# A four-stage graph network: n's h-products made beside the edge sums, whole index lists, and an add and a normalisation moved

### What does this kernel compute?

```python
# layer 0, attention and feed-forward
scores = sum(q[src] * k[dst]) / sqrt(D) + edge_attr @ eW + eb     # softmax over the edges of one dst
x = layer_norm(x + segment_sum(v[src] * attn, dst) @ oW + ob)
x = layer_norm(x + gelu(layer_norm(x @ f1W + f1b)) @ f2W + f2b)
# layer 1
out = fts @ W_l.T + segment_mean(fts[v], u) @ W_r.T               # then divided by its norm
# layer 2, gated: three times
m = h @ weight[i]; agg = segment_sum(m[src], dst)
r = sigmoid(agg @ w_ir.T + h @ w_hr.T + b_r);  z = sigmoid(agg @ w_iz.T + h @ w_hz.T + b_z)
n = tanh(agg @ w_in.T + b_in + r * (h @ w_hn.T + b_hn))
h = (1 - z) * n + z * h
# layer 3
out = concat([x, segment_mean(x[src], dst)]) @ weight
```

### Which lines change?

In gated layers two and three the h-product of n for the 49 tiles with in-edges is made in the first half: its h is loaded, multiplied, given its bias by ScalarE and stored to memory (`nh`); the second half loads it back in place of the product. The turn of h (the four transposes), its stores and the layer norm of layer three come one step later, in all three gated layers, with more buffers. The gathers of attention and of gated layers two and three are issued up to two tiles ahead. In attention the edges of a tile are ordered in blocks, so that the transposes write and the output product reads contiguous columns, and the output is stored in rows of 512 bytes. The feed-forward pass loads its index list whole, GpSimd issues a tile's gathers at the head of its step, the sum of rows and x moves from GpSimd to VectorE, and the normalisation becomes a scalar_tensor_tensor.

```diff
 class SegmentSums: def gather(self, pool, t):
-        wait(pool, self.summed, t.n - 3)
+        wait(pool, self.summed, t.n - 3 if self.carries else t.n - 1)
 def gated_layer(...):
-        d, hn = (f.sb(s, [P, 2, SUPER]) for s in ("d", "hn"))
-        outs = 6 if final else 2
+        hns = 2 if final else 4
+        d, hn = f.sb("d", [P, 2, SUPER]), f.sb("hn", [P, hns, SUPER])
+        outs = 5 if final else 2
...
+                    if e.n < HT:
+                        wait_alone(sp, early_made, e.n - 3)
+                        sp.dma_start(early[:, e.slot4, :], ht_in[e.n]).then_inc(early_loaded[e.slot4], 16)
...
+                        if t.has:
+                            wait_alone(sp, early_made, HT)
+                            wait_alone(sp, nh_stored[t.m % 2], 16 * (t.m // 2 + 1))
+                            wait_alone(sp, n1_done, t.n - 3)
+                            sp.dma_start(early[:, t.m % 4, :], g["nh"][t.m]).then_inc(early_loaded[t.m % 4], 16)
...
         @block.tensor
...
-                    wait(pe, n1_done, t.n)
-                    gate(ps_nh, 2, t, nh_made, True, False)
+                    if initial or not t.has:
+                        wait(pe, n1_done, t.n)
+                        gate(ps_nh, 2, t, nh_made, True, False)
...
-                if t := item_at(2):
+                if t := item_at(3):
                     wait(pe, h_done, t.n + 1)
                     wait(pe, out_done, t.n)
...
+                if not initial and (e := edges_at(2)) and e.n < HT:
+                    wait(pe, early_loaded[e.slot4], 16 * (e.u4 + 1))
+                    wait(pe, early_done, e.n)
+                    nc.tensor.matmul(ps_ni[:, :], whh[:, 2 * D:3 * D], early[:, e.slot4, :], start=True,
+                                     stop=True).then_inc(early_made, 1)
                 if e := edges_at(0):
                     sums.sum(pe, e)
...
         @block.vector
...
+                    else:
+                        wait(dve, early_loaded[t.m % 4], 16 * ((HT - t.m % 4 + 3) // 4 + t.m // 4 + 1))
+                        nc.vector.tensor_tensor(n1[:, t.slot, :], early[:, t.m % 4, :], r[:, t.slot, :],
+                                                ALU.mult).then_inc(n1_done, 1)
...
         @block.scalar
...
+                if not initial and (e := edges_at(2)) and e.n < HT:
+                    wait(act, early_made, e.n + 1)
+                    wait(act, nh_stored[e.slot], 16 * e.u)
+                    nc.scalar.activation(nh_out[:, e.slot, :], ps_ni[:, :], ACT.Identity,
+                                         bias=b_hh[:, 2:3]).then_inc(early_done, 1)
+                    wait(act, early_done, e.n + 1)
+                    act.dma_start(g["nh"][e.n], nh_out[:, e.slot, :]).then_inc(nh_stored[e.slot], 16)
 def attention_pass(...):
-                                 nm_tile(g["by_dst"], t)).then_inc(idx_loaded[t.slot4], 16)
+                                 g["edge_blocks"][t.n]).then_inc(idx_loaded[t.slot4], 16)
...
-                    wait(pool, rows_turned, t.n - 3)
+                    wait(pool, rows_turned, t.n - 1)
...
-                        nc.tensor.transpose(edge_columns(ps_send[:, :])[:, j, :], send[:, t.slot4, j, :], ...)
+                        nc.tensor.transpose(ps_send[:, j * P:(j + 1) * P], send[:, t.slot4, j, :], ...)
...
-                        last = nc.tensor.matmul(ps_out[:, j * D:(j + 1) * D], edge_columns(att[:, t.slot, :])[:, j, :],
+                        last = nc.tensor.matmul(ps_out[:, j * D:(j + 1) * D], att[:, t.slot, j * P:(j + 1) * P],
...
-                    act.dma_start(nm_tile(g["att_sums"], t), out[:, t.slot, :]).then_inc(stored[t.slot], 16)
+                    act.dma_start(part_tile(g["att_sums"], t.n, 0, D),
+                                  out[:, t.slot, :].rearrange("p (j d) -> p j d", j=J)).then_inc(stored[t.slot], 16)
 def ffn_pass(...):
+            sp.dma_start(idx[:, :, :], whole_list(g["ptr_dst"])).then_inc(idx_loaded, 16)
...
-                    wait_alone(sp, gathered[t.slot4], 64 * t.u4)
-                    sp.dma_start(idx[:, t.slot4, :], list_tile(g["ptr_dst"], t)).then_inc(idx_loaded[t.slot4], 16)
...
         @block.gpsimd
...
-                if t := tile_at(2):
-                    nc.gpsimd.tensor_tensor(flat(a[:, t.slot4, :, :]), flat(rows[:, t.slot4, :, :]),
-                                            flat(x[:, t.slot4, :, :]), ALU.add).then_inc(a_done, 1)
...
         @block.vector
...
-                        last = nc.vector.tensor_scalar(xh[:, t.slot4, j, :], a[:, t.slot4, j, :],
-                                                       mv[:, root_slot(t, LN1), LN1, j, 0:1], inverse(t, LN1)[:, j:j + 1],
-                                                       ALU.subtract, ALU.mult)
+                        last = nc.vector.scalar_tensor_tensor(
+                            xh[:, t.slot4, j, :], a[:, t.slot4, j, :], mv[:, root_slot(t, LN1), LN1, j, 0:1],
+                            inverse(t, LN1)[:, j:j + 1].broadcast_to([P, D]), ALU.subtract, ALU.mult)
...
+                if t := tile_at(2):
+                    nc.vector.tensor_tensor(flat(a[:, t.slot4, :, :]), flat(rows[:, t.slot4, :, :]),
+                                            flat(x[:, t.slot4, :, :]), ALU.add).then_inc(a_done, 1)
```

More of the change, by code:

```diff
@@ L372, in gated_layer @@
         ht_loaded = f.sems("ht_loaded", 4)
-        stored, ht_stored = f.sems("stored"), f.sems("ht_stored")
+        stored, ht_stored = f.sems("stored"), f.sems("ht_stored", 4)
         r_made, z_made, nh_made, ni_made, h_turned = (
@@ L378, in gated_layer @@
                                "h_done", "out_done"))
+        if not initial:
+            early = f.sb("early", [P, 4, SUPER])
+            nh_out = f.sb("nh_out", [P, 2, SUPER])
+            early_loaded, nh_stored = f.sems("early_loaded", 4), f.sems("nh_stored")
+            early_made, early_done = f.sem("early_made"), f.sem("early_done")
         if initial:
@@ L415, in step @@
                     sums.store_hots(sp, e)
-                if final and (t := item_at(5)) and t.has:
+                if final and (t := item_at(6)) and t.has:
                     wait(sp, stored[t.m % 2], 16 * (t.m // 2 + 1))
@@ L420, in step @@
                                  ).then_inc(back_loaded[t.m % 4], 16)
-            over_items(5 if final else 0, step)
+            over_items(6 if final else 0, step)
             if initial:
@@ L431, in step @@
             def step(edges_at, item_at):
-                if final and (t := item_at(5)):
+                if final and (t := item_at(6)):
                     ln.rstd(nc, pool, t, y_done)
@@ L435, in step @@
                     sums.gather(pool, e)
-                if final and (t := item_at(6)) and t.has:
+                if final and (t := item_at(7)) and t.has:
                     wait(pool, ids_made, 1)
@@ L444, in step @@
                             in_=back_x[:, t.m % 4, j, :], in_offset=None).then_inc(back_scattered[t.m % 4], 16)
-            over_items(6, step)
+            over_items(7 if final else 0, step)
             if final:
@@ L484, in step @@
                         last = nc.tensor.transpose(ps_out[:, j * D:(j + 1) * D],
-                                                   hn[:, t.slot, j * P:(j + 1) * P], g["ident"][:, :])
+                                                   hn[:, t.n % hns, j * P:(j + 1) * P], g["ident"][:, :])
                     last.then_inc(h_turned, 1)
@@ L496, in step @@
                     last.then_inc(h0_turned, 1)
+                if not initial and (e := edges_at(2)) and e.n < HT:
[3 more added lines that the diff above has]
+                                     stop=True).then_inc(early_made, 1)
                 if e := edges_at(0):
                     sums.sum(pe, e)
-            over_items(2, step)
+            over_items(3, step)
         @block.vector
@@ L521, in step @@
                     wait(dve, d2_done, t.n + 1)
-                    wait(dve, h_turned, t.n - 1)
+                    wait(dve, h_turned, t.n + 1 - hns)
                     if not final:
-                        wait(dve, ht_stored[t.slot], 16 * t.u)
-                    nc.vector.tensor_tensor(hn[:, t.slot, :], d[:, t.slot, :], n3[:, t.slot, :],
+                        wait(dve, ht_stored[t.slot4], 16 * t.u4)
+                    nc.vector.tensor_tensor(hn[:, t.n % hns, :], d[:, t.slot, :], n3[:, t.slot, :],
                                             ALU.add).then_inc(h_done, 1)
@@ L529, in step @@
                     wait(dve, n_done, t.n - 1)
-                    wait(dve, nh_made, t.n + 1)
                     wait(dve, r_done, t.n + 1)
-                    nc.vector.scalar_tensor_tensor(n1[:, t.slot, :], ps_nh[:, :], b_hh[:, 2:3], r[:, t.slot, :],
-                                                   ALU.add, ALU.mult).then_inc(n1_done, 1)
-                if final and (t := item_at(5)):
+                    if initial or not t.has:
```

(63 more changed lines are left out.)

### Where does the old version spend its time?

How to read it: one execution, slowest core, us unless ns; L and a number is a source line. 1 busy time by engine, 2 the same in 40 slices (tenths; PEclk the granted TensorE clock), 3 DMA queues, 4 the chain that set the end, 5 groups by cost and what they waited for, 6 DMA issues and landing times. The chain is left out here.

```text
span 6027.0 us, 75672 instructions
## 1 busy us (share of the span) xinstructions
PE 4279.1 (71%) x16190; PEld 2524.1 (42%) x16190; DVE 4070.7 (68%) x13522; ACT 2924.8 (49%) x6388; POOL 3629.7 (60%) x3234
## 2 busy tenths in 40 slices
PE   6577759999997556546665679967996669836643
PEld 3244434444443333334443445534443334336643
DVE  6576659999997444457775676557665889836633
ACT  0466637777775010146665345534443446536643
POOL 4676558888885888735555660056104757855355
PEclk8788869999998777778887899988998899977877
DMA  6233323333332444456665675457545667757621
GB/s 214 66 85 80 73 70 99 99 99 99 99 99 78 62 62 63 54 141 196 193 190 162 185 211 146 131 160 214 164 141 147 176 159 211 197 162 227 183 78 54
DMA packets 767598, 802.43 MB, mean 133 GB/s; under 512 B 139632, under 2 KB 527800, under 8 KB 767018
## 3 DMA queue, kind: packets, MB, share of 16 engines
q1 hardware_dynamic: 405354, 393.44, 23.5%
q0 software_dynamic: 117504, 209.42, 15.0%
q10 hardware_dynamic: 244288, 194.72, 9.7%
HBM read 445.32 MB, written 351.92 MB: 132 GB/s over the span
## 5 line engine op out<-in xcount | busy, mean ns | idle before, releaser
L462 PE MATMUL gate_bank<-gate_ht,gate_whh 128*128 128x512 f32 x1764 | 874.6, 618 | 32.5 <-DVE gate_n L532 22.2
L925 POOL DMA_INDIRECT xh<-mean_xh,mean_pos_all x392 | 378.0, 964 | 349.0 <-DVE mean_xh L1027 158.9
L462 PEld LDWEIGHTS gate_bank<-gate_ht,gate_whh 128*128 128x128 f32 x1764 | 341.3, 202 | 413.0 <-issue 381.6
L2053 PE MATMUL back_ps_sums<-back_same,back_rows 128*128 128x512 f32 x400 | 289.5, 890 | 285.7 <-DMA back_rows<-x_a,back_idx 285.7
L151 POOL DMA_INDIRECT ffn_rows<-att_sums,ffn_idx x392 | 409.0, 1043 | 114.8 <-issue 106.3
L289 POOL DMA_INDIRECT gate_rows<-h_a,by_pos x200 | 195.8, 979 | 433.3 <-POOLq L117 327.3
L1494 PE MATMUL ffn_ps_f<-ffn_hg,ffn_f 128*128 128x512 f32 x784 | 407.1, 616 | 46.4 <-ACT ffn_hg L1671 46.4
L458 PE MATMUL gate_bank<-by_rank,gate_win 128*128 128x512 f32 x882 | 435.1, 593 | 0.0
L1487 PE MATMUL ffn_ps_u<-ffn_xs_t,ffn_up_w 128*128 128x512 f32 x784 | 387.2, 596 | 1.1 <-issue 1.1
L583 ACT ACTIVATE gate_z<-gate_bank,gate_b_rz 128x512 f32<-128x512 f32 x294 | 201.5, 686 | 351.0 <-PE gate_bank L462 221.0
L2034 POOL DMA_INDIRECT back<-back_out,back_dest x200 | 324.3, 1621 | 68.0 <-issue 60.1
(11 more groups left out here) (270 smaller groups left out, 11984.1 us busy)
## 6 DMA issues: line engine op xcount, KB each, us to landing
mean_x<-x_a SPq DMA_DIRECT2D x196, 256.0 KB
back<-blank ACTq DMA_DIRECT2D x99, 264.0 KB, 4.6
mean_rows<-back SPq DMA_DIRECT2D x98, 264.0 KB
hp<-mean_xh SPq DMA_DIRECT2D x98, 264.0 KB
gate_x<-xh SPq DMA_DIRECT2D x98, 264.0 KB
gate_hot<-hot_rows SPq DMA_DIRECT2D x100, 256.0 KB
ffn_x<-in_x_in SPq DMA_DIRECT2D x98, 256.0 KB
ffn_xr<-in_x_in SPq DMA_DIRECT2D x98, 256.0 KB
```

Of the source, the lines that this page charges most:

```text
L462: last = nc.tensor.matmul(bank_[:, :], whh[:, c * D:(c + 1) * D], ht[:, t.slot4, :], start=not inputs, stop=True)
L925: nc.gpsimd.indirect_dma_start(out=g["xh"][:, :], out_offset=bass.IndirectOffsetOnAxis(ap=pos_all[:, t.n, j:j + 1], axis=0), in_=xh[:, t.n ...
L2053: last = nc.tensor.matmul(ps_sums[t.slot][:, :], rows[:, t.slot4, j, :], same[:, t.slot, j, :], start=j == 0, stop=j == J - 1)
```

### How fast was the old version?

| what | value |
|---|---|
| median of 3 runs | 6024.28 us (6012.01 to 6027.09) |
| profiled execution: its own time, its span | 6028.9 us, 6027.0 us |
| busy over the span: TensorE, VectorE, ScalarE, GpSimd | 71%, 68%, 49%, 60% |
| attention, 118 to 735 us: TensorE, VectorE, GpSimd busy | 424.0, 373.0, 420.6 of 617 us, clock 0.81 |
| feed-forward, start of a tile's store of y: three in a row | 1502.32, 1513.07 us, and 10.75 us before and after |
| gated layer three, first half, 4563 to 4935 us | TensorE 229.0, VectorE 293.1, GpSimd 255.0 of 372 us; DMA share 0.62, 169 GB/s |
| the node positions of the first mean layer, one whole-list load | issued at 2587.9 us, first read at 2633.8 us |
| DMA in all | 802.43 MB, 767598 packets |

### What was expected?

It took GpSimd and VectorE as nearly full in feed-forward, TensorE in layer two's second half, and transfers or VectorE in the first halves: 6024 - 63 - 68 + 48 - 12, about 5929 us; predicted 5930, range 5850 to 6000.

### Did it help?

The kernel now needs 2.6% less time.

The changed kernel takes 5863.74 us (median of 4 runs, 5849.05 to 5870.19). The ratio to the kernel before is 0.9736, with a 95% interval of 0.9713 to 0.9759. Its profiled execution has a span of 5868.4 us, 158.6 us less than before.

What follows compares the result with a forecast made beforehand.

Steps and rivals of the forecast that it cites:

- Feed-forward, forecast 63 us gained: Feed-forward pass: 0.9 us a tile, 88 us, gained, less 25 us for loading the whole index list at the start.
- The step that failed put TensorE next: Feed-forward pass: TensorE, 967 us busy, is the next bound at 9.9 us a tile, so 0.9 us a tile gained.
- The 25 us charged for the whole index list: Start of the feed-forward pass: loading the whole index list at once was expected to cost 25 us.
- The other list, first read 46 us after its issue: An index-list load first used 46 us after its issue, cited when charging 25 us in the feed-forward pass.
- VectorE gets 1.9 us back: Feed-forward normalisation: four tensor_scalars at 816 ns become scalar_tensor_tensors at 339 ns; net 1.2 us after the sum's 0.69.
- Layer two, forecast 38 us gained in the second half and 35 lost in the first: Gated layer two: one TensorE product of six goes, with the later turn, 38 us gained; added transfers lose 35 us.
- The cap on the DMA share, 0.87: Layer two's first half: about 300 us of DMA at a share of 0.87 makes the half take 345 us.
- the price of the 256 KB: Gated first halves: 256 KB more each way costs about 1.7 us of DMA a tile, for a 6.2 us step.
- The rival by which the first halves could move no more than 201 GB/s: Gated first halves stay at 201 GB/s, lose about 200 us instead of 48, total about 6080 us; no chance of its own.
- Layer three, forecast 30 us gained in the second half and 13 lost in the first: Gated layer three: 30 us less in the second half; first half, bound by VectorE with more room, loses 13 us.
- the step that failed named VectorE, TensorE and DMA: Layer three's second half: VectorE, TensorE and DMA share the load, and 30 us less was expected.
- Attention and the later turn, forecast 12 us: Attention and the later turn of h in layer one were expected to bring perhaps 12 us together.

### Why was the prediction right on the total and wrong in its parts?

The forecast was 5930 us, faster with a chance of 0.88, between 5850 and 6000 us. The time was 5863.74 us, near the low end. The main cause is one: **GpSimd's in-order queue set the period of the feed-forward pass, and the change took a 1.26 us sum off it.** The pass fell by 110 of the 158.6 us that the whole gained. With only that sum put back on GpSimd, the pass took 1125.3 us, against 1125.2 before the whole change. The sum's move gives all of this only together with the other form of the normalisation: with the tensor_scalar alone put back, the pass was 1081.7 us, 43.5 us shorter than before the change.

That the total fell inside the range is in part luck. The feed-forward pass gained 47 us more than forecast, layer two 32 us more and layer three's first half 15 us more, layer three's second half missed by 45 us the other way, and 11 us came from stages that the change does not touch.

- *Feed-forward, forecast 63 us gained.* Right in mechanism, wrong in size, in two terms. The step that failed put TensorE next, at its 967 us of busy time or 9.9 us a tile, and so granted 0.9 us: busy time is not need. In the changed kernel TensorE was busy for 925 us, 9.3 us a tile in the steady part, and the steady period fell from 10.73 to 9.48 us. That is close to GpSimd's sum of 1.26 us, and could have been read from its queue; with the sum back and all else kept, the period was 10.63 us. In GpSimd's queue two smaller things about cancel: one gather of four went from 1.26 to 0.95 us, and the gaps grew by 0.20 us. TensorE was next after all, and VectorE too: with 9.3 us each of work (VectorE's without its waiting, with its gaps) they are within 0.2 us of the new period, so little more can be had from GpSimd alone. The 25 us charged for the whole index list did not come: the first gather came 19.5 us after attention's last store instead of 12.1, but the first store of y came after 120.1 us instead of 121.8. The other list, first read 46 us after its issue, was no measure of one that weights and setup hide.
- *"VectorE gets 1.9 us back" from the other form of the normalisation.* Wrong. As a tensor_scalar again, beside a GpSimd that no longer made the sum there, it took 342 ns, no slower than the scalar_tensor_tensor at 346. Most of the 816 ns before was waiting for GpSimd's two sums. The form alone brought nothing, since the pass was as long as before with the sum on GpSimd. It did matter in another way: with it undone alone, one gather a tile went from 1.04 to 1.88 us and the pass grew by 66.5 us. So the two parts do not add up: the slow gather came only where the sum stood on VectorE. Its cause is open.
- The Trainium skill (SBUF — State Buffer, "Who interferes with whom") says that a tensor_scalar in a two-port mode and a GpSimd instruction exclude each other for whole instructions, whoever starts first. This case's trace agrees: with the sum back on GpSimd, the variances' tensor_scalar, 0.17 us of work, ended with GpSimd's two sums after 1.84 us.
- *Layer two, forecast 38 us gained in the second half and 35 lost in the first.* Measured 51 gained and 16 lost. The gain is TensorE's sixth product, and some of the rest of the change. With the h-product of n alone put back into the second half, that half was 294.4 us against 254.1, so 40 us are the product's. The loss was over-priced. The cap on the DMA share, 0.87, held: the share was 0.86, at 275 GB/s. The term that was too large is the price of the 256 KB that each tile loads and stores more, 1.7 us of DMA. The DMA's busy time rose from 216 us (0.70 of 309) to 275 us (0.86 of 320), which is 1.2 us for each of 49 tiles; at the cap that gives 316 us, and the half took 317.1. The rival by which the first halves could move no more than 201 GB/s fell with that number.
- *Layer three, forecast 30 us gained in the second half and 13 lost in the first.* Measured 14.8 lost and 2.1 gained. In the first half the forecast of the product's cost was nearly right: with the h-product of n alone put back into the second half, the first was 351.9 us against 362.9, so it cost 11 us, and the rest of the change hid that. In the second half, the step that failed named VectorE, TensorE and DMA as what shares the load of the second half. GpSimd set it: four scatters, an inverse root and the gaps are the whole 6.43 us. Taking a product off TensorE could not help. The early product hurt: the inverse root took 1.36 us with it and 1.08 us with the product alone put back, and that half was 12 us shorter (359.9 us). With one scatter in four left out, the half fell from 372.1 to 319.9 us, while the transfers rose from 222 to 252 GB/s, which shows the limit.
- The early product (the h-product of n made in the first half), the largest part of the edit, is so worth about nothing: 15 to 25 us gained in layer two, 23 us lost in layer three. With it undone alone the ratio was 0.9716, against 0.9736.
- *Attention and the later turn, forecast 12 us.* Attention's last store came 15.4 us earlier. Its output product's matmul fell from 397 to 275 ns when it read contiguous columns. This was not tried alone, and the same code ended attention anywhere from 762.2 to 775.2 us in seven traces. Gated layer one, which of the change has only the later turn of h with its stores and buffers, took 0.6 us less. In layers two and three the later turn and the gathers two tiles ahead, together, brought about 10 us each.

### What carries over to other kernels?

Add up each engine's own queue over one period, gaps between its instructions with it, before naming the bound: an engine whose sum is the period can be the limit though its busy share is well below 1 (GpSimd's was 0.83 in the feed-forward pass after the change). Do it stage by stage, and for GpSimd too: four gathers with their gaps were about 5.1 us of a period of 9.48. Where two queues are full, as GpSimd's and VectorE's were here, one of them may be full of waiting for the other. So do not take an instruction's duration as its cost while the other of the two runs: move the neighbour, and measure again.

### What did the runs show of the hardware that was not expected?

- A tensor_scalar on VectorE waited for GpSimd's tensor sums to end, in the feed-forward pass. Its mean in the steady part of the pass, for 128x16 elements, was 0.17 us before, 0.31 us after, 1.12 us with the tensor_scalar form alone put back, and 2.06 us with the sum back on GpSimd behind the gathers. The normalisation, which met the sums before, had 0.82 us apiece; with only the sum moved to VectorE, 0.34 us.
- GpSimd's inverse root of 128x4 elements took 1.37 to 1.39 us in all 35 tiles of the changed kernel's second half of layer three in which it met VectorE's product of two SBUF tiles and nothing else, and 1.04 us in the five in which it met no VectorE instruction. In the kernel whose product reads PSUM and SBUF (the h-product of n made in the second half) it took 1.04 to 1.05 us beside it, in 36 tiles. With one scatter of four left out and the early product kept, the roots that no longer met it took 1.04 us again (29 tiles), and those that did 1.37 to 1.39 us (10 tiles). The Trainium skill (SBUF — State Buffer, "Who interferes with whom") says that a VectorE instruction with two SBUF inputs contends with a GpSimd instruction that reads SBUF. This case's traces agree, with the 0.34 us more.
- One gather of four took 1.88 instead of 1.04 us in all of 65 tiles with tensor_scalar in place of the other form, though the VectorE instructions beside it were the same in kind and, within 0.03 us, in place. Every gather over 1.5 us in that pass, 129 in eight traces, had VectorE's sum of two SBUF tiles starting behind its start; without that sum on VectorE there was none. That is no cause yet, as many gathers that met it were not slow, and the cause is open.
- A first half that showed a DMA share of 0.70 and 201 GB/s went to 0.86 and 275 GB/s when 256 KB each way were added to a tile.
